# Two cross attentions of a 13-stage decoder rewritten around 80-column padded keys and 32-column value tiles

### What does this kernel compute?

```python
def _L0_xattn_ref(iQ, iK, iV, mask, Wq, Wk, Wv, Wo, sn_bias):
    ...
    scores = jnp.einsum('bhqd,bhkd->bhqk', q, k) / sqrt(D)
    scores = jnp.where(mask[:, None, :, :], NEG, scores)
    t = jax.nn.relu(scores + sn_bias)
    t = t * t
    attn = t / (t.sum(-1, keepdims=True) + IEPS)
    o = jnp.einsum('bhqk,bhkd->bhqd', attn, v)
    o = o.transpose(0, 2, 1, 3).reshape(b, nq, HSIZE)
    return o @ Wo.T
```

### What does the change do?

Both cross attentions go through a new class `Cross`; the old class and its sublayer function are deleted. Keys of the context are projected, split in a high and a low part and spread beside the norm, and four multiplications by constant columns give each of the 16 heads a padded operand of 80 key columns. Queries are spread once per group of four heads into an operand without zeros. Heads are handled in pairs: L0's rectified scores of two heads (two PSUM banks) go through one ACT instruction, and the mask is added in PSUM by a matmul of a bfloat16 mask with the identity, instead of a multiplication on DVE. Values go as 128x32 tiles, four heads in one bank; results are turned by PE, divided there row by row, turned back and projected. GpSimd no longer clears the operands of these stages, and the constants for the old spreading are neither loaded nor rounded. The weights `wk` are stored once instead of in strips.

```diff
-    add = {n: np.zeros((2, 4, 4, 4, 8), np.float32) for n in ("q_alibi", "k_alibi", "k")}
+    add = {n: np.zeros((2, 4, 4, 4, 8), np.float32) for n in ("q_alibi", "k_alibi", "k", "k_mask", "q")}
...
+    add["k_mask"][1, :, 3, :, 1] = halves(np.full(1, -1e9 * np.sqrt(8.0), np.float32))[0]
+    add["q"][0, :, 3, :, 1] = 1
...
-        if use == "thin":
-            self.q_heads = part(HEADS * N)
-            self.k_parts = part(N)
-            self.parts = {side: (part(N), part(N)) for side in "q"}
-            behind = HEADS * 128 + 128
-            self.spare = self.v[:, behind:behind + 3 * N]
-            self.guard_thin = self.v[:, behind + 3 * N:behind + 5 * N].rearrange("p (u i r) -> p u i r", u=2, i=NT)
+        if use == "cross":
+            self.parts = {"q": (part(N), part(N)), "k": (part(CTX_KEYS), part(CTX_KEYS))}
+            self.q_units = part(4 * N)
+            self.k_pads = part(HEADS * CTX_KEYS)
+            self.mask_lines = part(CTX_KEYS)
...
+        if between is not None:
+            between()
...
+CROSS_ORDERS = {
+    True: dict(tensor="wwwwpwwwxpxxpxvxepxvxexvewwve",
+               scalar="pxpxxpxvxpxvxxvv",
+               vector="xxxxxexxexee"),
+    False: dict(tensor="wwwwpspswwgxxpsgvxxpsgvexxgvexxvwwee",
+                scalar="ppxxpxvxpxvxxvxv",
+                vector="ssgsgsgegeee"),
+}
+CROSS_WARM_NORM, CROSS_WARM_PARTS = 6, 4
+class Cross:
...
+    def context_tensor(self, e):
+        co, s, w = self.sub.core, self.sub.s, self.sub.w
+        e.matmul(self.made("k"), w("wk"), co.ctx_raw_t[:, 0:CTX_KEYS], start=True, stop=True, skip_group_check=True)
+        e.matmul(self.made("v"), co.ctx_raw_t[:, 0:NC], w("wv"), start=True, stop=True, skip_group_check=True)\
+            .then_inc(s["v_made"], 1)
+        if self.relu:
+            co.keep_warm(e, CROSS_WARM_NORM // 2, 2)
+            e.wait_ge(s["mask_read"], 1)
+            for i in range(NT):
+                last = e.transpose(co.ps[0:NC, self.GUARD_BANK, i * 128:i * 128 + 128], co.keep_rows[:, i * NC:i * NC + NC],
+                                   co.c("identity"))
+            last.then_inc(s["mask_turned"], 1)
...
+    def context_scalar(self, e):
+        co, s, w = self.sub.core, self.sub.s, self.sub.w
+        e.wait_ge(s["v_made"], 1)
+        e.activation(co.v_narrow[0:NC, 0:BANK].rearrange("p (h r) -> p h r", r=32)[:, :, 0:8],
+                     self.made("v").rearrange("p (h d) -> p h d", d=8), ACT.Copy).then_inc(s["v_kept"], 1)
+        e.activation(co.parts["k"][0][:, :], self.made("k"), ACT.Identity,
+                     bias=w("bk") if "bk" in self.sub.at else 0.0).then_inc(s["high"], 1)
...
+    def context_vector(self, e):
+        co, s, w = self.sub.core, self.sub.s, self.sub.w
+        e.wait_ge(s["high"], 1)
+        high, low = co.parts["k"]
+        source = self.made("k")
+        if "bk" in self.sub.at:
+            ins = e.scalar_tensor_tensor(out=low[:, :], in0=source, scalar=w("bk"), in1=high[:, :].bitcast(F32),
+                                         op0=ALU.add, op1=ALU.subtract)
+        else:
+            ins = e.tensor_tensor(low[:, :], source, high[:, :].bitcast(F32), ALU.subtract)
+        ins.then_inc(s["low"], 1)
...
+    def gpsimd(self, e):
+        co, s = self.sub.core, self.sub.s
+        if not self.relu:
+            e.tensor_copy(co.mask_lines[:, :], co.mask_vec[:, :]).then_inc(s["mask_lined"], 1)
+        else:
+            e.wait_ge(co.mask_loaded, 32)
+            e.tensor_scalar(co.keep_rows[:, :], co.mask_rows[:, :], 1.0, 0.0, ALU.mult, ALU.add)\
+                .then_inc(s["mask_read"], 1)
...
+    def keys_tensor(self, e):
+        co, s = self.sub.core, self.sub.s
+        e.wait_ge(s["low"], 1)
+        if not self.relu:
+            e.wait_ge(s["mask_lined"], 1)
+        for c in range(4):
+            r, out = slice(32 * c, 32 * c + 32), co.ps[:, c, 0:CTX_KEYS]
+            high, low = co.parts["k"]
+            e.matmul(out, self.quad("k_high", c), high[r, :], start=True, stop=False, skip_group_check=True)
+            last = e.matmul(out, self.quad("k_low", c), low[r, :], start=False, stop=self.relu,
+                            skip_group_check=True)
+            if not self.relu:
+                at = slice(32 * c, 32 * c + 2)
+                last = e.matmul(out, co.quad("line_k_mask")[at, :], co.mask_lines[at, :], start=False, stop=True,
+                                skip_group_check=True)
+        last.then_inc(s["k_spread"], 1)
...
+    def keys_vector(self, e):
+        co, s = self.sub.core, self.sub.s
+        e.wait_ge(s["k_spread"], 1)
+        pads = co.k_pads[:, :].rearrange("p (c j k) -> p c j k", c=4, j=4)
+        source = co.ps[:, 0:4, 0:CTX_KEYS]
+        for j in range(4):
+            e.tensor_scalar(pads[:, :, j, :], source, co.c("quad_columns")[:, 2 + j:3 + j], None, ALU.mult)\
+                .then_inc(s["pads_made"], 1)
...
+    def spread_tensor(self, e, c):
+        co, s = self.sub.core, self.sub.s
+        if c:
+            e.wait_ge(s["q_kept"], c)
+        else:
+            e.wait_ge(s["low"], 2)
+        high, low = co.parts["q"]
+        out = co.ps[:, self.SPREAD_BANK, 0:self.nq]
+        r = slice(32 * c, 32 * c + 32)
+        e.matmul(out, self.quad("q_high", c), high[r, 0:self.nq], start=True, stop=False)
+        last = e.matmul(out, self.quad("q_low", c), low[r, 0:self.nq], start=False, stop=self.relu)
+        if not self.relu:
+            at = slice(32 * c, 32 * c + 2)
+            last = e.matmul(out, co.quad("line_q")[at, :], co.quad("line_one_and_position")[at, 0:self.nq],
+                            start=False, stop=True)
+        last.then_inc(s["spread"], 1)
...
+    def pair_tensor(self, e, n):
+        co, s = self.sub.core, self.sub.s
+        c = n // 2
+        if n >= 2:
+            e.wait_ge(s["relu" if self.relu else "probs"], n - 1)
+        if n % 2 == 0:
+            if self.relu:
+                e.wait_ge(s["q_kept"], c + 1)
+            else:
+                e.wait_ge(s["guarded"], c + 1)
+        if n == 0 and self.relu:
+            e.wait_ge(s["mask_kept"], 1)
+        if n == 0:
+            e.wait_ge(s["pads_made"], 4)
+        for part in range(2):
+            at = part * self.nq
+            out = co.ps[0:CTX_KEYS, self.pair_bank(n) + at // BANK, at % BANK:at % BANK + self.nq]
+            if self.relu:
+                e.matmul(out, co.identity_b[0:NC, 0:CTX_KEYS], co.mask_b[0:NC, :], start=True, stop=False,
+                         skip_group_check=True)
+            last = e.matmul(out, self.pad(2 * n + part), self.q_unit(c), start=not self.relu, stop=True,
+                            skip_group_check=True)
+        last.then_inc(s["expo"], 1)
...
+    def value_tensor(self, e, c):
+        co, s = self.sub.core, self.sub.s
+        e.wait_ge(s["probs"], 2 * c + 2)
+        if c >= 2:
+            e.wait_ge(s["lifted"], c - 1)
+        for j in range(4):
+            h = 4 * c + j
+            at = h % 2 * self.nq
+            last = e.matmul(co.ps[32 * j:32 * j + 32, 4 + c % 2, 0:self.nq], co.v_narrow[0:NC, h * 32:h * 32 + 32],
+                            self.probs(h // 2)[0:NC, at:at + self.nq], start=True, stop=True, skip_group_check=True,
+                            tile_position=(0, 32 * j))
+        last.then_inc(s["valued"], 1)
...
+    def ending_tensor(self, e, c):
+        co, s = self.sub.core, self.sub.s
+        e.wait_ge(s["lifted"], c + 1)
+        self.turn_wait(e, ("e", c))
+        if c == 3:
+            e.wait_ge(s["q_kept"], 4)
+        for i in range(self.tiles):
+            e.transpose(self.turned(c, i), self.lifted(c)[:, i * 128:i * 128 + 128], co.c("identity"))\
+                .then_inc(s["o_turned"], 1)
...
+    def tensor(self, e):
+        co, s, w = self.sub.core, self.sub.s, self.sub.w
+        self.keys_tensor(e)
+        e.wait_ge(s["v_kept"], 1)
+        e.wait_ge(s["features"], 2)
+        e.matmul(self.made("q"), w("wq"), co.xt[:, 0:self.nq], start=True, stop=True)\
+            .then_inc(s["projected"], 1)
+        ended = False
...
+        for kind, n in self.order["scalar"]:
+            if kind == "p":
+                e.wait_ge(s["spread"], n + 1)
+                e.activation(self.q_unit(n), co.ps[:, self.SPREAD_BANK, 0:self.nq], ACT.Copy)\
+                    .then_inc(s["q_kept"], 1)
+            elif kind == "x":
+                e.wait_ge(s["expo"], n + 1)
+                bank = self.pair_bank(n)
+                if self.relu:
+                    if n >= 2:
+                        e.wait_ge(s["probs"], n - 1)
+                    e.activation(co.p[0:NC, 2 * (n % 2):2 * (n % 2) + 2, :], co.ps[0:NC, bank:bank + 2, :], ACT.Relu,
+                                 scale=self.scale, bias=w("sn_bias")[0:NC, 0:1]).then_inc(s["relu"], 1)
+                else:
+                    e.activation(self.probs(n)[0:NC, :], co.ps[0:NC, bank, :], ACT.Exp, scale=self.scale)\
+                        .then_inc(s["probs"], 1)
+            else:
```

(204 more changed lines are left out.)

950 lines of the change are left out of this document (126 added, 824 removed).

### What did one profiled run look like?

How to read it: one execution, slowest core, us unless ns; L and a number is a source line. 1 busy time by engine, 2 the same in 40 slices (tenths; PEclk the granted TensorE clock), 3 DMA queues, 4 the chain that set the end, 5 groups by cost and what they waited for, 6 DMA issues and landing times.

```text
span 819.7 us, 11689 instructions; the slowest of 8 cores (808.6 to 819.7 us)
## 1 busy us (share of the span) xinstructions
PE 769.7 (94%) x4117; PEld 455.4 (56%) x4117; DVE 497.5 (61%) x1072; ACT 450.6 (55%) x858; POOL 214.2 (26%) x245
## 2 busy tenths in 40 slices
PE   8999889999998999999998999989999899999997
PEld 4565335765443465555554555754545667776576
DVE  5564696667761778887644514448883477754543
ACT  3346452355366887777522374557864187742432
POOL 3120400012110156555640000011565035343000
PEclk8899798987999999999999999999999799996999
DMA  5000201020000000000002001000000400014000
GB/s 164 1 1 1 107 0 40 1 104 1 0 1 1 29 1 1 0 2 1 1 1 78 14 1 70 1 11 1 0 1 1 148 0 2 2 45 174 1 2 7
DMA packets 3779, 20.83 MB, mean 25 GB/s; under 512 B 701, under 2 KB 1546, under 8 KB 2954
## 3 DMA queue, kind: packets, MB, share of 16 engines
q1 hardware_dynamic: 3722, 20.09, 7.1%
HBM read 19.95 MB, written 0.13 MB: 25 GB/s over the span
## 4 chain that ended last, share of the span: by engine, by line


## 5 line engine op out<-in xcount | busy, mean ns | idle before, releaser
L3176 ACT ACTIVATE v<-ps 128x512 f32<-128x512 f32 (+2 forms) x137 | 87.9, 678 | 56.7 <-PE ps L3114 54.3
L2336 DVE TENSOR_REDUCE guard_wide<-ps 128x1 f32<-128x512 f32 (+1 forms) x128 | 81.5, 654 | 25.4 <-PE ps L2016 17.5
L3210 DVE TENSOR_REDUCE guard_narrow<-ps 128x2 fp32r<-128x1024 f32 (+4 forms) x68 | 63.4, 969 | 29.1 <-PE ps L3077 28.4
L3114 PE MATMUL ps<-room 128*128 128x512 f32 (+4 forms) x256 | 73.7, 382 | 2.9 <-ACT v L3176 2.3
L2059 PE MATMUL ps<-room 128*128 128x512 f32 (+4 forms) x184 | 74.5, 406 | 0.5 <-ACT p L2283 0.5
L610 PE MATMUL ps<-idle,identity_b 128*128 128x512 bf16 x253 | 69.7, 410 | 1.3 <-issue 0.3
L2283 ACT ACTIVATE v<-ps 128x512 f32<-128x512 f32 (+1 forms) x104 | 55.8, 563 | 26.6 <-PE ps L2061 12.7
L2081 PE MATMUL ps<-v 128*64 128x512 f32 (+5 forms) x248 | 66.3, 514 | 0.0
L2358 DVE RECIPROCAL o<-o 128x128 f32<-128x128 f32 x54 | 51.3, 951 | 22.8 <-ACT o L2273 21.5
L2061 PE MATMUL ps<-room 65*128 65x512 f32 (+4 forms) x184 | 65.2, 355 | 0.0
L2319 DVE TENSOR_TENSOR room<-ps,room 64x512 fp32r<-64x512 f32 (+2 forms) x96 | 55.3, 576 | 12.4 <-ACT room L2227 9.7
(11 more groups left out here) (407 smaller groups left out, 1555.6 us busy)
## 6 DMA issues: line engine op xcount, KB each, us to landing
v<-in_L_ffn_gate_up SPq DMA_DIRECT2D x1, 2816.0 KB, 15.0
weights_odd<-in_L_ffn SPq DMA_DIRECT2D x1, 2135.0 KB, 9.4
weights_odd<-in_L_attn SPq DMA_DIRECT2D x1, 2113.0 KB, 8.2
weights_odd<-in_L_xattn SPq DMA_DIRECT2D x1, 2050.0 KB, 8.2
weights_odd<-in_L_ffn SPq DMA_DIRECT2D x1, 1540.0 KB, 8.9
weights_odd<-in_L_xattn SPq DMA_DIRECT2D x1, 1359.0 KB, 6.1
weights_odd<-in_L_attn_g SPq DMA_DIRECT2D x1, 912.5 KB, 4.5
weights_even<-in_L_attn_l SPq DMA_DIRECT2D x1, 896.5 KB, 4.5
```

The costliest lines, as they stand in the source:

```text
L2336: e.tensor_reduce(g[:, t[0], 64:65], bank[:, 0:self.score_keys(t[0])[0]], AX.X, ALU.max, negate=True)\
L3114: last = e.matmul(ps[:, bank, at:at + wide], self.pad(h)[:, kt * 128:kt * 128 + 128], self.q_unit(u)[:, first:first + wide], start=mask is ...
L3176: e.activation(out, src, ACT.Exp, scale=self.scale).then_inc(s["probs"], 1)
L3210: last = e.tensor_reduce(out, source, AX.X, ALU.max, negate=True)
```

### How fast was the old version?

| | us |
|---|---|
| median of 3 runs (lowest, highest) | 821.12 (820.69, 828.46) |
| the profiled execution's own time | 821.62 |
| its span on the slowest core, core 7 | 819.7 |
| spans of the eight cores | 808.6 to 819.7 |
| granted clock of TensorE, by core | 0.956 to 0.973 |
| 82 to 126 us (inside the first cross attention): PE / DVE / ACT / POOL busy, granted clock | 37.55 / 33.99 / 21.79 / 9.76, 0.88 |
| 739 to 780 us (the second one, and the start of the next stage): the same | 37.91 / 20.78 / 15.34 / 5.47, 0.83 |
| the first self attention, same core: last lift of values on ACT starts | 77.01 |
| the same: the norm of the next stage aggregates on DVE | 82.07 |
| the same: 128x512 exponent on ACT at 69.73 / 128x512 score matmul on PE at 70.11 | 0.59 / 0.48 |
| a spread matmul of 32x512 in the first cross attention at 90.62 / at 94.41 us | 0.46 / 0.79 |

### What happened to the run time?

Run time went down by 2.8%.

| | before | after |
|---|---|---|
| median, us | 820.9 (4 runs) | 797.47 (4 runs) |
| ratio of after to before, 95% interval | | 0.9723 (0.9679 to 0.9768) |
| the profiled execution: slowest core, us | 819.7 | 795.4 |
| median of the eight cores, us | 812.3 | 790.7 |

The highest of the four times after, 846.62 us, belongs to an execution that was disturbed on the chip, and ratios here leave such executions out. The gain is 22.7 us by the ratio (19.0 to 26.4 us). In the profiled executions the slowest core gains 24.3 us and the median core 21.6 us.

A forecast was written before the change was run, and what follows sets the result against it. Both cross attentions were taken to lie wholly on the path that sets the end, the first paced by VectorE, then TensorE. Savings of 14 and 13 us sum to 27 us, giving 794 us, range 784 to 804.

The forecast's parts named there:

- the second term: Second cross attention: 43.7 us before would become 30 us, 13 us less.
- VectorE sets the pace in the first cross attention: First cross attention before the change: two VectorE products of 0.69 us per head, one head every 1.33 us.
- TensorE becomes the limit: First cross attention after: TensorE needs 20 to 22 us for sixteen heads; stage 34 to 36 us, 14 less.
- the 9 us of preparation: First cross attention: norm and projections up to the first pair of heads take 9 us.
- The second cross attention takes 30 us, 13 less: Second cross attention: 16 us of TensorE work, 2 of warming, 8 before and 4.5 behind.
- The strongest way to a slower end: Both cross attentions: lower TensorE clock doubles its 38 us of work, giving 832 us; chance of a slower kernel 0.02.
- nothing else is touched: All other stages stay as they were, so both cross attentions lie wholly on the path that sets the end.

### Why the prediction held, and where its terms were off

The forecast was 794 us with a range of 784 to 804; measured were 797.5 us, 22.7 us less than before instead of 27. Two of its terms were off, in opposite directions: the first cross attention gained 18.5 us instead of 14, the second 5.2 instead of 13, and the stage behind lost 1.7. That the errors partly cancelled is luck; the error of 7.8 us in the second term is nearly as large as the half width of the range, 10 us.

The main cause of the outcome: the first cross attention fell from 49.7 to 31.2 us in the median of the cores, 18.5 of the 21.6 us that the median core gained, because VectorE's and TensorE's work per head fell together. With the mask put back on VectorE as a product the stage took 39.5 us, with the value matmuls made 128 columns wide again 40.3 us; the old kernel, rid of its mask product alone, still took 45.3 us, since TensorE then set 1.09 us a head where VectorE had set 1.33. Either half of the change alone is held up by the other engine; the two losses of 8.3 and 9.1 us are not parts of a sum. The time of this stage at 1.2 GHz fell too, from 10.2 to 1.0 us, but that is a small part: before, the core with 6.8 us of it took 49.2 us and the seven with 10.2 took 49.7 to 49.9; after, cores with none took 31.1 us and those with 3.1 to 3.4 took 31.6 to 31.7. At some 0.5 us for 3.4 us the 9.2 us are worth about 1.5 us, an estimate. The second cross attention gave 5.2 us, and 10.0 when idle matmuls in its waits kept TensorE at 2.4 GHz.

- "VectorE sets the pace in the first cross attention": right, 1.33 us a head before, and a product back on VectorE gave 2.39 us for two heads. It left out how near TensorE stood behind it; the step did not need it, since the value tiles came in the same change.
- "TensorE becomes the limit, 20 to 22 us for sixteen heads, stage 34 to 36 us, 14 us less": the mechanism was right, the term too large. TensorE was busy 16.1 of 17.2 us from the first pair to the last lift. The first spread and seven of the nine warming matmuls lie ahead of the first pair, inside the 9 us of preparation, so a sum over all sixteen heads' spreads and warming counts them twice; and a pair took 1.1 us, not 1.3. Against that, values of four heads took 1.07 us and not 0.5: the row of 1.06 us for eight matmuls had been read as eight heads, but each float32 matmul is recorded in two parts, so it was four. Preparation of 8.6 us (forecast 9) and tail of 5.3 us (forecast 5) were right. The old stage was also a little longer than the forecast's 49 us: on its core the next aggregation stands at 131.90 us and not at about 131.3.
- "The second cross attention takes 30 us, 13 less": the mis-sized term. 30 us was what it takes at 2.4 GHz (29.9 us with waits filled by idle matmuls); in the change it took 34.7 us, because every core ran 24 to 28.6 us of it at 1.2 GHz. And 13 us was reckoned from the 43.7 us of the slowest core, whose own stage held 13.7 us at 1.2 GHz; five of eight cores had taken 39.8 to 39.9 us.
- "The strongest way to a slower end is that TensorE, emptier, is granted the lower clock through both stages": half of this came true, in the second cross attention alone. Its price was far under the 18 us that doubled matmul time would have made there: 4.8 us in the stage and 1.7 us in the one behind. At full clock TensorE waits 0.77 us for VectorE and 0.48 us for ScalarE in each four heads and has room for 0.60 us of idle matmuls, where at 1.2 GHz it waits 0.18 and 0.56 us, so most of the halved speed was hidden in waits. In the first cross attention the opposite happened: it lost the 10.2 us at 1.2 GHz that it had before.
- That nothing else is touched: right for the other stages, which moved by less than 1 us in sum, but not for the stage behind the second cross attention, which inherited 3.2 us of the low clock.

The Trainium skill, page "TensorE: Matmul & The Clock Gate", section "HAM oscillation", describes matmul loops that fall back to the low clock because of idle gaps. The runs with the changed kernel agree in kind: the long fall began 8 to 11 us into the second cross attention with the waits in place and 14.7 to 17.5 us with only the early ones filled; with all filled three cores had one of 6.8 us and five none before 29 us. That TensorE then stayed at 1.2 GHz for 27.3 us or more, while on one core it was busy 14.2 of 17.3 us, is what the trace shows beside it. The kernel before fell to 1.2 GHz in this stage too, on one core behind 7.2 us in which TensorE was busy 7.16, so idle gaps are not the only way there; what else decides stays open.

### What carries over to other kernels?

When two engines stand within a quarter of a microsecond of each other per step, price a change on both: the gain ends where the second one stands, and only a change that relieves both passes it. When a stage loses matmul work faster than it loses waits, check whether TensorE's clock falls there, ask for the price by what TensorE waits for at full clock, and look at the stage behind as well. Read a stage's time before on several cores, not on the slowest alone, and check how many records one matmul leaves before dividing a row by its count.

### What did the runs show of the hardware?

- The low clock lasted far longer than any wait ahead of it. In the second cross attention of the changed kernel it lasted 27.3 to 30.7 us in one piece on all eight cores; from the stage's start to its fall core 6 had TensorE busy 5.93 of 7.90 us. With 12 idle matmuls ahead of the first pair it lasted 20.5 us, with 10 behind it 13.7 to 20.5 us.
- A fall came almost without idle time in TensorE's records: in the kernel before, core 7 went to 1.2 GHz behind 7.20 us of the second cross attention with 7.16 us busy, and stayed there for 13.7 us. The same code had this fall on three of eight cores in one execution and 3.4 us on the other five; with only the first cross attention edited it had it on seven.
- 1.2 GHz instead of 2.4 GHz made four heads of the second cross attention 17% slower, 4.97 against 4.24 us, and its whole steady part 25%, 17.30 against 13.80 us, though the same four pair matmuls went from 0.67 to 1.11 us.
